# The fifth matmul of a split product over 192 features: 128 contraction rows in place of 64

**Profile.** One profiled execution on the slowest core, in us unless ns is written; L12 is line 12 of the kernel. 1 busy time (PEld: TensorE's weight loads), 2 busy tenths in 40 slices (PEclk: granted clock), 3 DMA queues, 4 the chain that ended last, 5 costly groups with the idle time before them and its releaser, 6 DMA issues. The chain is left out here.

```text
span 1405.0 us, 26258 instructions
## 1 busy us (share of the span) xinstructions
PE 990.7 (71%) x8607; PEld 634.8 (45%) x8608; DVE 839.3 (60%) x1398; ACT 566.5 (40%) x974; POOL 473.8 (34%) x385
## 2 busy tenths in 40 slices
PE   2792846536979999913788898888880305999990
PEld 2692323233545555502345454445570202777770
DVE  3685966566754444456268778688738742333335
ACT  0243120053533333314567667666403432444441
POOL 4104126735401222204455455455302272222220
PEclk9896557958989999965679889898795557999996
DMA  5251400022621122152300000000002172112114
GB/s 135 69 155 44 104 0 0 8 117 63 225 84 44 53 55 53 48 197 50 75 2 2 3 1 1 2 1 2 1 0 85 49 264 55 50 53 53 52 41 160
DMA packets 53513, 86.25 MB, mean 61 GB/s; under 512 B 19108, under 2 KB 44168, under 8 KB 50368
## 3 DMA queue, kind: packets, MB, share of 16 engines
q1 hardware_dynamic: 45305, 69.55, 16.9%
q0 software_dynamic: 7584, 15.62, 3.2%
q10 hardware_dynamic: 551, 0.06, 0.0%
HBM read 58.89 MB, written 25.92 MB: 60 GB/s over the span
## 5 line engine op out<-in xcount | busy, mean ns | idle before, releaser
L816 POOL DMA_INDIRECT sums<-f_ys,f_xb x86 | 82.5, 959 | 353.6 <-DVE f_ys L984 353.6
L974 DVE TENSOR_TENSOR f_gl<-f_pt,f_gh 128x512 f16<-128x512 f32 (+1 forms) x104 | 82.8, 796 | 122.0 <-ACT f_gh L866 122.0
L1034 PE MATMUL f_py<-f_w,f_gh 128*128 (+1 forms) x1004 | 118.6, 247 | 6.5 <-DVE h L979 4.7
L968 DVE SCALAR_TENSOR_TENSOR f_g<-f_ph,f_act 128x512 f32<-128x512 f32 x61 | 42.0, 689 | 105.4 <-ACT f_act L855 105.4
L810 POOL DMA_INDIRECT slots<-f_xr,f_pos x72 | 76.3, 1060 | 61.2 <-DVEq L946 39.8
L1034 PEld LDWEIGHTS f_py<-f_w,f_gh 128*128 128x128 f16 x1004 | 88.1, 98 | 9.8 <-DVE f_gl L974 4.9
L855 ACT ACTIVATE f_act<-f_ph 128x512 f32<-128x512 f32 x61 | 36.4, 597 | 133.7 <-PE f_ph L87 133.7
L1405 POOL TENSOR_TENSOR at_qsl<-at_qs,at_qsh 128x864 f16<-128x864 f32 x32 | 58.3, 1823 | 94.3 <-ACT at_qsh L1294 85.4
L1045 PE MATMUL f_pt<-ident,f_g 128*128 128x128 f32 x502 | 77.4, 284 | 6.2 <-DVE f_gl L974 6.2
L1401 POOL TENSOR_TENSOR at_ss<-at_ss,at_sq 128x288 f32<-128x288 f32 x80 | 63.5, 794 | 35.6 <-ACT at_sq L1276 30.9
L866 ACT ACTIVATE f_gh<-f_pt 128x512 f16<-128x512 f32 (+1 forms) x104 | 71.3, 686 | 9.1 <-PE f_pt L1045 8.4
(11 more groups left out here) (356 smaller groups left out, 2941.0 us busy)
## 6 DMA issues: line engine op xcount, KB each, us to landing
f_wst<-in_f_w SPq DMA_DIRECT2D x9, 1408.0 KB
f_wst<-in_f_w SPq DMA_DIRECT2D x8, 1344.0 KB, 7.3
pp_x<-in_x SPq DMA_DIRECT2D x18, 480.0 KB, 3.4
f_xb<-slots SPq DMA_DIRECT2D x86, 96.0 KB, 1.9
f_xr<-sums SPq DMA_DIRECT2D x6, 1152.0 KB, 7.6
slots<-fill SPq DMA_DIRECT2D x10, 679.0 KB, 12.7
pp_wl<-in_tok_w SPq DMA_DIRECT2D x5, 720.0 KB, 14.0
f_xb<-slots SPq DMA_DIRECT2D x86, 33.0 KB, 1.9
```

Of the source, the lines that this page charges most:

```text
L816: nc.gpsimd.indirect_dma_start(out=sums, out_offset=bass.IndirectOffsetOnAxis(ap=xb[u][:, ROW + DB - 1:ROW + DB].bitcast(I32), axis=0), in ...
L974: TT(gl[:, u % 2], pt[:].rearrange("p (m q) -> p m q", m=nm), gh[:, u % 2], ALU.subtract).then_inc(gl_done, 1)
L1034: ins = nc.tensor.matmul(py[:, 0:D], a[:, v, k, :], w[:, e, o + k * D:o + (k + 1) * D], start=(j == 0 and k == 0), stop=(j == 2 and k == n ...
```

**Timings so far.**

| | before |
|---|---|
| device time, median of 3 | 1414.14 us (1410.17 to 1417.72) |
| span of the profiled execution | 1405.0 us |
| TensorE matmul busy (PE) | 990.7 us, 71% |
| TensorE weight load busy (PEld) | 634.8 us, 45% |
| VectorE / ScalarE / GpSimd busy | 839.3 / 566.5 / 473.8 us |

**Computes.**

```python
h = tok(x)                                        # patches -> LayerNorm -> projection to 192
h = ln(h + sdconv(h))                             # v = h @ pt_w.T
# 8 experts of 512, top 2, and a shared expert
logits = xf @ gate_w.T
y = y + cw[:, e:e+1] * ((silu(xf @ w1[e].T) * (xf @ w3[e].T)) @ w2[e].T)   # for each expert
y = y + (silu(xf @ ws1.T) * (xf @ ws3.T)) @ ws2.T
h = ln(h + y)
# attention, 12 heads of 64
q, k, v = split(h @ w_qkv.T);  q, k scaled by their norms over the sequence;  softmax(q k / scale) v
h = ln(h + attention @ w_out.T + b_out)
# 8 experts of 768, top 2, no gate product: silu(x @ w1[e]) @ w2[e]
logits = tokens @ router_w
h = ln(h + experts(h))
```

**Modification.** The fifth matmul reads all 128 partitions of both operands. Its columns, its place and the number of instructions stay; the sum gains the term low x low of features 128 to 191. It is used in 172 products of the sorted blocks, 36 of the shared expert, 160 of attention (64 `five`, 96 `five_t`), 36 of the two routers (8 columns each) and 18 of the convolution's values.

```diff
@@ def five(nc, out, xh, xl, ah, al, b, start=True): @@
     nc.tensor.matmul(out, xl[:, 0], ah, start=False, stop=False)
     nc.tensor.matmul(out, xh[:, 0], al, start=False, stop=False)
     nc.tensor.matmul(out, xh[:, 1], b, start=False, stop=False)
-    return nc.tensor.matmul(out, xl[0:DB, 1], b[0:DB], start=False, stop=True)
+    return nc.tensor.matmul(out, xl[:, 1], b, start=False, stop=True)
@@ def five_t(nc, out, ah, al, b, xh, xl): @@
     nc.tensor.matmul(out, ah, xl[:, 0], start=False, stop=False)
     nc.tensor.matmul(out, al, xh[:, 0], start=False, stop=False)
     nc.tensor.matmul(out, b, xh[:, 1], start=False, stop=False)
-    return nc.tensor.matmul(out, b[0:DB], xl[0:DB, 1], start=False, stop=True)
+    return nc.tensor.matmul(out, b, xl[:, 1], start=False, stop=True)
```

**Effect.** Faster: a run takes 3.6% less time than it did.

| | before | after |
|---|---|---|
| device time, median | 1412.67 us (5 runs, 1408.30 to 1417.72) | 1360.21 us (5 runs, 1359.77 to 1368.11) |
| ratio | | 0.9639, 95% interval 0.9616 to 0.9663 |
| span of the profiled execution | 1405.0 us | 1366.4 us |

A forecast was written before the change was run, and what follows sets the result against it. TensorE was taken to bound both expert stages. Sorted blocks 33, shared expert 5, attention 20, routers and convolution 5 make 63 us; 60 were taken: 1414 - 60 = 1354 us, 8 in 10 between 1335 and 1378.

The forecast's parts named there:

- The main cause: Fifth matmul: its 64-row load cannot run ahead between 128-row ones; equal shapes save about 0.19 us per sorted-block product.
- the forecast's risk on the other side: Saturated blocks: more active rows could lower the granted clock to 0.97 over some 340 us, costing 10 us: 1424 us.
- wholly on the path: Sorted blocks: the saving of all 172 products, 0.19 us each, shortens the kernel in full, 33 us.
- 20 us forecast: Attention: 160 products worth about 34 us on TensorE, counted at 60% for ScalarE's evictions and a busy VectorE.
- The small terms: Shared expert: 7 us less waits on VectorE, 5; routers and convolution: 10 us at most, mostly beside VectorE chains, 5.
- The two terms of the experts: Expert products: 33 us from the 172 in sorted blocks and 5 us from the shared expert's 36.

**Why the prediction was right, and where its sum was off.**

**The main cause, forecast and shown.** The kernel went from 1412.7 to 1360.2 us because 64-row weight loads no longer stand between 128-row ones. Before, the load for the fifth matmul did not start until that matmul could start, nor did the load of the 128-row matmul behind it, while the others of the product were loaded a matmul ahead; each such switch cost about 0.10 us at full clock (0.31 against 0.22 us from start to start with 512 columns, 0.26 against 0.16 with 384). With the 64 rows kept, but two 64-row matmuls put side by side in every block, so that two of its four switches were gone, the kernel took 1397.8 us against 1410.8, and the step between the two neighbours was 0.23 us: so it is the switch and not the small load. With 96 rows in place of 64 it took 1364.5 us against 1409.9, as with 128: so it is not any difference in rows either. The page "TensorEngine Tiling (Array Packing)" of the Trainium skill has under "Key Properties" the words "Mode switching requires drain", a change of tiling mode against a mere change of tile. The runs agree if a 64-row matmul counts as such a mode, which no trace names; the price here is about 0.10 us a switch, with 64 and 96 rows on different sides of it.

**The load took about as long with twice the rows.** In the sorted blocks a 64-row load took 93 ns and a 128-row one 98, and the steps from start to start were 0.22 us with 128 rows, so doubling the rows cost nothing there. The Trainium skill's page "TensorE: Matmul & The Clock Gate" says under "LDWEIGHTS (loading the stationary operand)" that a load's columns count, not its contraction. The trace agrees in the sorted blocks; the convolution's 18 loads of the fifth matmul went from 100 to 151 ns, and its stage took as long as before. That more active rows would lower the granted clock was the forecast's risk on the other side; it stayed 1.00 in the saturated blocks.

**The step that failed in the sorted blocks was "wholly on the path": 33 us forecast, 17.5 in the traces.** The forecast took the saving of all 172 products, 0.19 us each, to reach the end. TensorE's own gaps did go, and for a little more than that price: 0.46 us a block of two products, as the transposes behind the second one also ran 0.06 us closer together. But the distance between blocks fell only by 0.28 us in the first experts and 0.14 in the second, because the step ahead of the first matmul of a block's product grew from 0.109 to 0.214 and 0.373 us. There TensorE's sequencer, the part that issues its instructions, loads the block's expert number (300 ns) and computes with it (151 ns). The gaps before had let the sequencer run ahead and hide this: the matmul started 0.66 us after the sequencer was through (median). Without them TensorE waits for it and starts 0.27 us after it. By the medians of that step this costs (0.105 + 0.264) x 43 = 16 us. With one constant expert in place of the loaded number, which leaves the routing of weights out, the step was 0.109 us again, and the changed kernel fell from 1360.2 to 1340.8 us, the unchanged one only from 1410.8 to 1404.1. The change is thus worth 63 us without that load and its arithmetic and 52 with them. In the traces of the two kernels with a constant, the change shortens the sorted blocks by 37.4 us, and the sequencer's work costs the changed kernel 21.5 us of that. That the second experts lose more fits their 18 short matmuls a block, for which the sequencer also computes weight addresses; this was read in the trace and not tried alone. With the change made in the experts' first product only, shared expert included, the kernel gained 22.3 us.

**Attention: 20 us forecast, 19.7 measured alone, in part by luck.** The forecast counted both sides of all 160 products, 34 us of TensorE's time, and let 60% of it through. TensorE's busy time in the stage fell by 36 us, but that is not the gaps alone. Behind 32 of the 160 fifth matmuls come other small matmuls (the 2-row masks of the scores, or the mixing); there the step out of the fifth was 0.223 us before and 0.216 after (medians), where the undisturbed step is 0.123, so on that side a switch stayed and almost nothing was saved. And the mean granted clock of the stage rose from 0.82 to 0.85, also with attention changed alone, and stayed at 0.82 with the experts changed alone. Weighted by the granted clock, TensorE's busy time fell from 242.8 to 220.8 us of full clock, which is about 27 us at 0.82; the other 9 are the clock, by this estimate. Less of it reached the end than forecast: the stage shrank by 15.2 us of 36 in the trace of the whole change and by 18.4 of 37 with attention changed alone, while the waits for ScalarE to empty the one bank of queries and keys went from 24.3 to 35.2 us. What the clock carries of the 15 us was not separated. One trace gives an estimate: with attention's code unchanged the stage once took 356.5 us in place of 350.9, with 19 us more at the lower clock; at that rate the 25 us less of the changed kernel would be worth 7.

**The small terms.** The shared expert's tiles gave 0.3 us of the 5 forecast: there the wait of the transposes for VectorE's `f_gl` grew from 5.1 to 10.7 us. The two routers gave 2.5 and 1.4 us of the stretches that hold them, the convolution nothing to be seen. Of the 52.5 us, 22.3 and 19.7 are the experts' product and attention, 4 the routers; the 6.5 left are about what these medians scatter, and are not explained further. The terms added up to 63 us, of which 60 were taken. The two terms of the experts, 38 us together, came to 22.3; the 6.5 us that no term holds made up for part of that, so it is partly luck that the total of 52.5 came so near to the 60.

**What to carry to other kernels.**

Look in TensorE's timeline for weight loads that start only with their own matmul: here a chain of 128-row matmuls with a 64-row one in it paid about 0.10 us on each side, and filling the rows up to the neighbours' size with data that the sum may hold, or putting the small ones side by side, took that back at no cost in columns (filling up with zeros was not tried). Count only the sides whose neighbour then matches: next to the small matmuls of attention the step stayed 0.22 us, where 0.12 is undisturbed. Then ask what the gaps were hiding: on the saturated TensorE of the sorted blocks the sequencer's register loads and address arithmetic came next, and took back 21.5 of 37.4 us. In attention, where the engine wasn't saturated, a bit under half of its saving reached the end (15.2 of 36 us, 18.4 of 37).

**What the runs showed of the hardware that was not expected.**

- Of the two contraction sizes tried in place of 128, 64 rows count as a switch and 96 rows do not. The 72-row transposes of attention go with 128 too: the step from the fifth matmul to them was 0.281 us with 64 rows and 0.163, the undisturbed one, with 128 (medians).
- A load of one number from memory by TensorE's sequencer takes 300 ns, with 151 ns of arithmetic behind it, and left the step ahead of the product at 0.109 us before, but lengthened it by 0.105 us a block in one stage and 0.264 in the other after (medians).
- The granted clock of attention was 0.80 to 0.82 in the traces of the four kernels whose attention was left alone, with TensorE busy 297 to 303 us there, and 0.85 to 0.86 in the four whose attention was changed, with TensorE busy 259 to 261 us.
